# Linear attention branch: k in pairs of heads, and the output projection in three passes of fp16 halves split on chip

## What was changed

Two neighbouring heads of k are projected by one matmul (128 weight columns against all 256 tokens of the turn). After turn 0, ScalarE evicts all k units and GpSimd adds them up; a small fp32 matmul with stacked identities folds the two heads, and VectorE copies the sum. The output projection becomes three passes of fp16 halves. Wo is scaled by a power of two (from its largest absolute value) and split once on chip, in eight chunks, by ScalarE and GpSimd. The quotients `o_s` are split in 32 pieces per turn: ScalarE writes the rounded half, VectorE the rest, and TensorE multiplies the piece. The pieces stand behind the last four q units (two each) and the eight v units (three each). The product phase uses four PSUM slots instead of three, and one buffer for x instead of two.

```diff
-    Y_PIECES = 4
-    Y_PIECE = LD // Y_PIECES
+    Y_PIECE = 2
+    Y_PIECES = LD // Y_PIECE
+    WO_CHUNK = 8
+    WO_CHUNKS = LD // WO_CHUNK
+    PEAKS = 4
     Y_BANK = 6
 
     UNITS_OF_TURN = []
     for n in range(NG):
-        UNITS_OF_TURN += [("out", 2 * n), ("out", 2 * n + 1), ("late_k" if n % 2 else "k", n // 2)]
-    UNITS_OF_TURN += [("q", g) for g in range(NG)] + [("v", g) for g in range(NG)]
-    SLOTS = 3
-    PER = {"k": NP, "late_k": NG - NP, "q": NG, "v": NG, "out": NO}
-    WEIGHT = {"q": 0, "k": 1, "late_k": 1, "v": 2}
+        UNITS_OF_TURN += [("out", 2 * n), ("out", 2 * n + 1), ("k", n)]
+    KSUM_AFTER = NG // 2
+    UNITS_OF_TURN += [("q", g) for g in range(KSUM_AFTER)] + [("ksum", 0)] + [("q", g) for g in range(KSUM_AFTER, NG)]
+    UNITS_OF_TURN += [("v", g) for g in range(NG)]
+    PRODUCT_PHASE = 3 * NG
+    SLOT_OF = {unit: place % 4 if place < PRODUCT_PHASE else (place - PRODUCT_PHASE) % 3
+               for place, unit in enumerate(UNITS_OF_TURN)}
+    Y_SLOT = 3
+
+    Y_AFTER = {}
+    piece = 0
+    for unit in [("q", g) for g in range(KSUM_AFTER, NG)] + [("v", g) for g in range(NG)]:
+        count = 2 if unit[0] == "q" else 3
+        Y_AFTER[unit] = range(piece, piece + count)
+        piece += count
+    assert piece == Y_PIECES
+    PER = {"k": NG, "ksum": 1, "q": NG, "v": NG, "out": NO}
+    WEIGHT = {"q": 0, "k": 1, "v": 2}
...
+        def o_buffers(c):
+
+            return {0: 2, TURNS - 1: Y_PIECES}.get(c, 4)
+
+        def o_half(c, piece, part):
+
+            size = Y_PIECE * WT
+            n = piece % o_buffers(c)
+            if c == 0:
+                return first_halves[:, n, part, :]
+            at = (2 * n + part) * size
+            if c == TURNS - 1:
+                return lin_parts[:, at:at + size]
+            return wo_raw(WO_CHUNKS - 1).bitcast(FP16)[:, at:at + size]
+
+        def o_piece(piece):
+            return o_s[:, piece * Y_PIECE:(piece + 1) * Y_PIECE, :].rearrange("p j s -> p (j s)")
...
+            def add_k(t, n):
+
+                pool.wait_ge(taken["k"], done("k", t, n))
+                if n > 1:
+                    pool.wait_ge(k_added, nth(t - 1, NG - 1, n - 2))
+                nc.gpsimd.tensor_tensor(k_acc[:, :, :], k_acc[:, :, :], k_parts[n], ALU.add).then_inc(k_added, 1)
...
+            def low_wo(c):
+                pool.wait_ge(wo_high, nth(c, 2, 1))
+                nc.gpsimd.tensor_tensor(wo_chunk(c, LOW), wo_raw(c), wo_chunk(c, HIGH), ALU.subtract).then_inc(wo_low, 1)
+
+            pool.wait_ge(top_ready, 1)
+            nc.gpsimd.partition_all_reduce(wo_scale[:, 1:2], wo_scale[:, 0:1], P, REDUCE_MAX).then_inc(all_top_ready, 1)
+            for c in range(3):
+                low_wo(c)
+            for t in range(1, TURNS):
+                if t == 1:
+                    low_wo(3)
+                    low_wo(4)
+                for n in range(1, NG):
+                    add_k(t, n)
+                if t == 1:
+                    for c in range(5, WO_CHUNKS):
+                        low_wo(c)
+                finish(t - 1)
...
+            def take_k(t, n):
+                act.wait_ge(filled["k"], done("k", t, n))
+                if n == 0:
+                    act.wait_ge(filled["ksum"], done("ksum", t - 1, 0))
+                if n % 2:
+                    act.wait_ge(filled["out"], done("out", t, 2 * n + 1))
+                nc.scalar.activation(k_parts[n], by_pair(n), ACT.Relu).then_inc(taken["k"], 1)
...
+            def high_wo(c):
+                if c == 0:
+                    act.wait_ge(wo_step, 5)
+                else:
+                    act.wait_ge(wo_low, c)
+                for to in (wo_chunk(c, HIGH), wo_raw(c)):
+                    nc.scalar.activation(to, wo_raw(c), ACT.Identity, scale=wo_scale[:, 4:5]).then_inc(wo_high, 1)
+
+            def high_o(c, piece):
+
+                if piece == 0:
+                    act.wait_ge(taken["out"], done("out", c + 1, NO - 1))
+                    if c == 1:
+                        act.wait_ge(wo_low, WO_CHUNKS)
+                    if c == TURNS - 1:
+                        act.wait_ge(filled["v"], done("v", TURNS - 1, NG - 1))
+                spent = nth(c, Y_PIECES, piece) - o_buffers(c)
+                if c < TURNS - 1 and spent > 0:
+                    act.wait_ge(y_step, spent)
+                nc.scalar.activation(o_half(c, piece, HIGH), o_piece(piece), ACT.Copy).then_inc(o_high, 1)
 
             for t in range(TURNS + 1):
-                for n in range(NG):
-                    if n % 2 and t < TURNS:
-                        take_late_k(t, n // 2)
-                if t < TURNS:
+                if 0 < t < TURNS:
+                    for n in range(NG):
+                        if t == 1 and n < 2:
+                            high_wo(3 + n)
+                        take_k(t, n)
+                    if t == 1:
+                        high_wo(5)
+                for kind in ("q", "v") if t < TURNS else ():
                     for g in range(NG):
-                        take_q(t, g)
+                        if kind == "q":
+                            take_q(t, g)
+                        if t == 1 and (kind, g) in (("q", 3), ("q", 5)):
+                            high_wo(6 + (g - 3) // 2)
+                        for piece in Y_AFTER.get((kind, g), ()) if t else ():
+                            high_o(t - 1, piece)
+                if t == TURNS:
+                    for piece in range(Y_PIECES):
+                        high_o(t - 1, piece)
...
+            def take_ksum(t):
+
+                dve.wait_ge(filled["ksum"], done("ksum", t, 0))
+                folded = slot("ksum", 0)[:, 0:WT]
+                nc.vector.tensor_copy(k_sum[:, :], folded).then_inc(ksum_ready, 1)
+                if t:
+                    dve.wait_ge(filled["out"], done("out", t, NO - 1))
+                nc.vector.tensor_copy(v_s[:, :, LD:LD + 1], folded.unsqueeze(2)).then_inc(taken["ksum"], 1)
+                dve.wait_ge(ksum_ready, t + 1)
...
+            def find_wo_peak(n):
+                rows = LD // PEAKS
+                dve.wait_ge(wo_in, 3 * 16)
+                nc.vector.tensor_reduce(wo_peak[:, n:n + 1], wo_sb[:, n * rows:(n + 1) * rows, :].rearrange("p j n -> p (j n)"),
+                                        AX_X, ALU.max, apply_absolute_value=True).then_inc(peak_ready, 1)
+
+            def top_of_wo():
+                dve.wait_ge(peak_ready, PEAKS)
+                nc.vector.tensor_reduce(wo_scale[:, 0:1], wo_peak[:, :], AX_X, ALU.max).then_inc(top_ready, 1)
+
+            def scale_of_wo():
+
+                dve.wait_ge(all_top_ready, 1)
+                nc.vector.tensor_scalar(wo_scale[:, 1:2], wo_scale[:, 1:2], 2.0 ** -50, None, ALU.max).then_inc(wo_step, 1)
+                dve.wait_ge(wo_step, 1)
+                nc.vector.tensor_scalar(wo_scale[:, 2:3].bitcast(I32), wo_scale[:, 1:2].bitcast(I32), 0x7F800000, None,
+                                        ALU.bitwise_and).then_inc(wo_step, 1)
+                dve.wait_ge(wo_step, 2)
+                nc.vector.tensor_scalar(wo_scale[:, 3:4], wo_scale[:, 2:3], 2.0 ** (1 - W_TOP), None, ALU.mult).then_inc(wo_step, 1)
+                dve.wait_ge(wo_step, 3)
+                nc.vector.tensor_tensor(wo_scale[:, 5:6], wo_scale[:, 3:4], keep["w_scale"][:, 2, 3:4], ALU.mult).then_inc(wo_step, 1)
+                nc.vector.reciprocal(wo_scale[:, 4:5], wo_scale[:, 3:4]).then_inc(wo_step, 1)
+
+            def low_o(c, piece):
+                dve.wait_ge(o_high, nth(c, Y_PIECES, piece))
+                nc.vector.tensor_tensor(o_half(c, piece, LOW), o_piece(piece), o_half(c, piece, HIGH), ALU.subtract) \
+                    .then_inc(o_low, 1)
+
+            nc.vector.tensor_copy(ident[HALF:P, 0:HALF], ident[HALF:P, HALF:P]).then_inc(fold_ready, 1)
             for t in range(TURNS + 1):
-                for n in range(NG):
-                    if t:
-                        for g in (2 * n, 2 * n + 1):
-                            invert(t, g)
-                            take_out(t, g)
-                    if n % 2 == 0 and t < TURNS:
-                        sum_k(t, n // 2)
+                if t:
+                    for g in range(NO):
+                        invert(t, g)
+                        take_out(t, g)
+                else:
+                    for n in range(NG):
+                        sum_k(n)
+                    find_wo_peak(0)
+                    find_wo_peak(1)
                 if t < TURNS:
-                    for g in range(NG):
-                        scale_v(t, g)
+                    take_ksum(t)
+                    if t == 0:
+                        find_wo_peak(2)
+                        find_wo_peak(3)
+                        top_of_wo()
+                    for kind in ("q", "v"):
+                        for g in range(NG):
+                            if kind == "v":
+                                scale_v(t, g)
```

(167 more changed lines are left out.)

10 lines of the change are left out of this document (1 added, 9 removed).

## The computation

```python
xn = layernorm(x)
q = relu((xn @ Wq).reshape(b, s, 64, 64)) * SCALE      # likewise k without SCALE, v without relu
kv = einsum('bsid,bsjd->bsdj', k, v)
out = einsum('bsid,bsdj->bsij', q, kv)
q_norm = einsum('bsid,bsd->bsi', q, k.sum(axis=2))
s = (out / (q_norm[..., None] + EPS)).reshape(b, s, 64 * 64) @ Wo + bo
x = x + s * silu(ffn(xn))                              # ffn: two layers of windowed attention and MLP
```

## Baseline

| what | value |
|---|---|
| time, median of 3 runs | 991.07 us (990.74 to 997.94) |
| profiled execution, its own time | 991.09 us |
| span of its trace | 989.3 us |
| mean granted clock of TensorE | 0.963 |
| TensorE matmul busy | 861.3 us (87%) |
| TensorE weight load busy | 672.3 us (68%) |
| VectorE busy | 586.3 us (59%) |
| ScalarE busy | 406.2 us (41%) |
| GpSimd busy | 361.8 us (37%) |

### Profiler output for the unedited kernel

How to read it: one execution, slowest core, us unless ns; L and a number is a source line. 1 busy time by engine, 2 the same in 40 slices (tenths; PEclk the granted TensorE clock), 3 DMA queues, 4 the chain that set the end, 5 groups by cost and what they waited for, 6 DMA issues and landing times.

```text
span 989.3 us, 41263 instructions
## 1 busy us (share of the span) xinstructions
PE 861.3 (87%) x19080; PEld 672.3 (68%) x19080; DVE 586.3 (59%) x987; ACT 406.2 (41%) x945; POOL 361.8 (37%) x480
## 2 busy tenths in 40 slices
PE   2687989999599999876799989989899998999976
PEld 0344555555355555534788989889899898898966
DVE  7768779888588787633075281662725727348171
ACT  1267677877388888633312113022130221312200
POOL 6466656575367675200404023040140401403100
PEclk9589999999799999978799999999999999999999
DMA  7004100000000000004400000000000000000000
GB/s 218 1 1 185 73 2 2 1 2 1 1 2 1 2 2 2 2 0 85 101 5 4 3 16 4 14 4 4 15 4 14 5 3 15 4 10 8 4 9 7
DMA packets 12540, 20.67 MB, mean 21 GB/s; under 512 B 3236, under 2 KB 11216, under 8 KB 11728
## 3 DMA queue, kind: packets, MB, share of 16 engines
q1 hardware_dynamic: 12368, 18.03, 6.2%
HBM read 16.98 MB, written 1.05 MB: 18 GB/s over the span
## 4 chain that ended last, share of the span: by engine, by line
PE 44%; DVE 7%; issue 2%; ACT 0%; POOL 0%; POOLq 0%; DVEq 0%
PE psum L1383 27%; PE psum L1412 12%; PE psum L1398 5%; DVE k_acc L1316 2%; DVE o_s L1343 2%; DVE v_s L1324 1%; DVE k_acc L1313 1%; DVE recip L1335 1%; DVE denom L1332 1%; ACT v_s L1278 0%; POOLq L1143 0%; POOL y_sb L1259 0%; POOL y_sb L1257 0%; ACT y_sb L1292 0%; DVEq L1323 0%
## 5 line engine op out<-in xcount | busy, mean ns | idle before, releaser
L1383 PE MATMUL psum<-xn_t,lin_w 128*64 128x128 f16 x9216 | 281.7, 221 | 17.5 <-DVE k_acc L1316 6.8
L1383 PEld LDWEIGHTS psum<-xn_t,lin_w 128*64 128x64 f16 x9216 | 265.1, 111 | 29.1 <-DVE k_acc L1316 9.0
L1324 DVE TENSOR_TENSOR v_s<-psum,k_sum 128x1024 f32<-128x1024 f32 x64 | 78.4, 1225 | 214.8 <-PE psum L1383 209.9
L1226 POOL TENSOR_TENSOR v_s<-v_s 128x1024 f32<-128x1024 f32 x24 | 56.8, 2368 | 189.2 <-ACT v_s L1278 141.0
L1412 PE MATMUL psum<-wo_sb,o_s 64*128 64x128 f32 x2048 | 122.1, 275 | 1.6 <-DVE o_s L1343 1.6
L1412 PEld LDWEIGHTS psum<-wo_sb,o_s 64*128 64x128 f32 x2048 | 116.6, 188 | 4.3 <-issue 1.7
L1278 ACT ACTIVATE v_s<-psum 128x1024 f32<-128x1024 f32 x32 | 32.8, 1025 | 207.6 <-PE psum L1383 207.6
L529 ACT ACTIVATE prob<-psum,negmax,rn 128x128 f32<-128x128 f32 x256 | 113.2, 464 | 4.1 <-POOL negmax L410 2.7
L1398 PE MATMUL psum<-v_s,q_s 64*64 64x65 f32 x4096 | 85.3, 223 | 27.4 <-DVE v_s L1324 11.9
L1398 PEld LDWEIGHTS psum<-v_s,q_s 64*64 64x64 f32 x4096 | 71.6, 134 | 39.0 <-DVE v_s L1324 12.9
L1285 ACT ACTIVATE q_s<-psum 128x1024 f32<-128x1024 f32 x64 | 65.6, 1025 | 76.1 <-PE psum L1383 76.1
(11 more groups left out here) (144 smaller groups left out, 1237.8 us busy)
## 6 DMA issues: line engine op xcount, KB each, us to landing
wo_sb<-in_L_attn_Wo SPq DMA_DIRECT2D x2, 2048.0 KB, 18.0
lin_w<-in_L_attn_Wq SPq DMA_DIRECT2D x1, 2048.0 KB, 8.2
lin_w<-in_L_attn_Wk SPq DMA_DIRECT2D x1, 2048.0 KB, 13.4
lin_w<-in_L_attn_Wv SPq DMA_DIRECT2D x1, 2048.0 KB, 17.8
wqkv_sb<-in_L_ffn_wqkv SPq DMA_DIRECT2D x2, 768.0 KB, 5.2
lin_w<-in_L_attn_x SPq DMA_DIRECT2D x2, 512.0 KB, 6.1
lin_w<-rotary SPq DMA_DIRECT2D x1, 1024.0 KB, 7.2
x_back<-in_L_attn_x SPq DMA_DIRECT2D x8, 128.0 KB, 2.1
```

What stands on the lines that cost most here:

```text
L1226: nc.gpsimd.tensor_tensor(late_acc, late_acc, part, ALU.add).then_inc(late_added, 1)
L1324: nc.vector.tensor_tensor(v_s[:, :, g * GH:(g + 1) * GH], by_head("v", g).rearrange("p n s -> p s n"), k_sum[:, :].unsqueeze(2).broadcast_ ...
L1383: last = nc.tensor.matmul(by_head(kind, g)[h * HALF:(h + 1) * HALF, n, :], weight(WEIGHT[kind], i, a), xn_t[:, b, t, h, :], start=(k == 0) ...
```

## Forecast, written ahead of the run

TensorE sets the time in middle turns of about 63 us; 133 us more in seven stretches, about 15 given back by the product phase, perhaps 10 for the weights: +127, shaded to +121, so 1112 us, range 1065 to 1150.

## On the chip

Run time went up by 15.0%.

| what | before | after |
|---|---|---|
| time, median of 4 runs | 993.04 us | 1141.72 us (1136.04 to 1144.13) |
| ratio after / before, 95% interval | | 1.150 (1.146 to 1.154) |
| span of the trace | 989.3 us | 1142.3 us |
| mean granted clock of TensorE | 0.963 | 0.923 |
| TensorE matmul busy | 861.3 us (87%) | 877.7 us (77%) |

The kernel became 15% slower. (The kernel before has one run more here than in the table ahead of the change; in the series of the experiments it took 990.2 us.) The turns first: from the first product of one turn to that of the next the timeline before gives 63.1 us on average; after the change turn 1 takes 115.7 us (504.42 to 620.10) and turns 2 to 7 take 80.7 us on average.

What follows compares the result with a forecast made beforehand.

Steps and rivals of the forecast that it cites:

- The relay: Each q or v unit with pieces: TensorE waits for that unit's eviction and pieces; v about 4.3 us, q about 4.2 us.
- The stretch of q, v and output projection: The part of each turn after the product phase: 58 us against 39, 19 us more, in seven turns 133 us.
- The product phase: Products and k in each turn: bound by TensorE instead of VectorE, about 21 us, 2.5 us less; about 15 us given back.
- seven folds of 1 us: Fold of the k heads, counted as 1 us inside the 58 us stretch of each of seven turns.
- The weights, prepared once: Scaling and splitting the output weights once, by ScalarE and GpSimd, delaying turn 1's k evictions: perhaps 10 us more.
- a shading of 6 us: Final adjustment of the whole kernel's forecast: the sum of +127 us was shaded to +121.
- The way to the other side: Pieces ready before TensorE asks: seven times 6 us less, 10 us for preparation, about 960 us; faster was given 0.07.

## Review

### Why the prediction was right, and what it left out

The kernel took 1141.7 us instead of 993.0. The main cause is the order of the work: after the change TensorE projects a unit of q or v, then waits until that same unit has been evicted and the pieces behind it have been split, and only then goes on. With TensorE taking the pieces one unit later, and nothing else changed, the kernel took 960.1 us: 182 us less than with the change, and 30 us less than the kernel before took in the same series (990.2).

- **The relay.** The prediction said that ScalarE, VectorE and TensorE keep each piece behind the same unit, that a v unit would take 4.3 us and a q unit with pieces 4.2. Undisturbed units took 4.30 and 4.19 us. The sum of eviction and pieces could be taken from durations before the change (1.23 us for the v eviction, 0.4 for a piece by the 512-column operation; 0.41 measured), because the order of waits in the diff made a chain of them. One detail was otherwise: in the v units from turn 2 on ScalarE was no link, since it had rounded the pieces ahead (in one such unit it was done at 918.94 us, while TensorE still projected until 919.94); the sum for a v unit had counted only VectorE's share, so it held. In the q units all three engines were links.
- **The stretch of q, v and output projection.** Forecast 58 us against 39. At the full clock it was 57.5 us, as the run showed in which TensorE's wait was filled with matmuls whose result is overwritten. In the trace of the changed kernel three such stretches, with the clock partly low, took 58.7, 59.8 and 64.3 us.
- **The product phase.** Forecast 21 us against 24; it took 20.1 us. With the k part alone the kernel took 961.1 us, 29 us less than before, and its turns were 3.5 us shorter. The forecast of this gain was right in kind and too small: 15 us in the product phases less seven folds of 1 us, so 8.
- **The weights, prepared once.** Forecast about 10 us. Leaving the preparation out saved 26.6 us by the medians; by the traces 22.5 us of it are the preparation's own, 20.8 of them in turn 1 (94.9 us instead of 115.7). The chain from VectorE's largest value through ScalarE and GpSimd, chunk by chunk, delayed the k evictions of turn 1, as said (7 us), but it also held up the q and v stretch of that turn (14 us); and the prediction had not seen that the pieces of turn 1 have two buffers and not four, which puts a second wait of 0.64 us into each v unit there.
- **The clock, which the prediction did not price.** While TensorE waited 1.65 to 2.04 us in every unit of about 4.2, its granted clock fell in parts of the stretches (0.84 from 640.2 to 704.5 us), and projections of 1.53 us became up to 2.77 us. With the wait filled the clock stayed at 1.00 in turns 2 to 7 and the kernel took 1108.2 us, so the low clock cost 33.5 us by the medians, 31 of them found in turns 1 to 7 of the traces. This is the missing term: the forecast of 1112 us lies beside the run at the full clock. The Trainium skill, "TensorE: Matmul & The Clock Gate", section "A second HAM failure mode: psum-queue depth-cycling", tells of another kernel in which short idle times between groups of matmuls made the clock swing between its two levels; this trace agrees, with waits of 1.65 to 2.04 us and stretches at 0.84 to 0.97. That the forecast lies so near to 1108.2 us is partly luck: it put the gain of the k part some 21 us too small, which made it too high, and the preparation 13 to 17 us too small and a shading of 6 us made it too low, so that these errors nearly cancel.
- **The way to the other side.** The prediction named it: if the pieces were ready before TensorE asks, about 960 us. The reordered kernel took 960.1. But the sum behind it differs from what was said, so that the number met is luck. The k part alone gives 961.1, so with the order mended the fp16 output projection is worth nothing in all. Its matmuls take 11.8 us per turn (384 of them, 36 in 1.11 us) and not the 10.8 of the forecast; its middle turns are 2.5 us shorter (57.1 against 59.6), 15 us in six turns, and turn 1 with the preparation is 16 us longer (75.8 against 59.6).

In shares of the 182 us between the change and the reordered kernel: 33.5 us are the clock, by the run with the wait filled; the rest, some 148 us, is the relay itself, of which turns 2 to 7 alone hold 6 x (77.7 - 57.1) = 124 us (turns 2 to 7 with the wait filled against those of the reordered kernel). What of turn 1 belongs to the two buffers alone was not tried.

### What to carry to other kernels

Where a piece of work passes through several engines that each run in order, ask of the consumer what it could do while the piece is made, and put the piece at least one unit behind on the consumer alone; here that one move was worth 182 us with no work saved. A gain in matmul time counted here only once the engines that feed the matmuls were ahead of them, and a price list of added operations would have said little: VectorE was busy for 666 us and ScalarE for some 535 us both in the kernel of 1141.7 us and in that of 960.1. When a forecast leaves TensorE waiting in every unit, as here 1.65 to 2.04 us in some 4.2 us, price the lower clock as well.

### What the runs showed of the hardware

The granted clock did not follow the pattern of waits one to one. In the same turn, and with waits of 1.65 us in every v unit, the first v unit stood at the lower level (1.2 GHz) and those from the third on at the full one (2.4 GHz); in the turn from 884 us the clock fell among the q units, with waits of 1.89 us. Why one unit fell and the next did not stays open. The rows below, of the kernel after the change, are from two units of the same kind in turn 2:

```profile
667.19 2.77 PE L1518 MATMUL psum<-xn_t,lin_w 128*64 128x128 f16 x48
671.62 2.10 PE L1571 MATMUL psum<-wo_sb 64*128 64x128 f16 x36 [1.65 <-DVE wo_sb L1460]
...
678.72 1.53 PE L1518 MATMUL psum<-xn_t,lin_w 128*64 128x128 f16 x48
681.91 1.18 PE L1571 MATMUL psum<-wo_sb 64*128 64x128 f16 x36 [1.66 <-DVE wo_sb L1460]
```

The same 48 matmuls take 2.77 and 1.53 us, and the same 36 take 2.10 and 1.18. More work on TensorE (4032 matmuls that nobody reads) made the kernel 33.5 us faster.
